# Counts stage of a four-layer graph network: TensorE's places loaded in four parts, behind twelve zero products

**Trace summary.** One profiled execution on the slowest core, in us unless ns is written; L12 is line 12 of the kernel. 1 busy time (PEld: TensorE's weight loads), 2 busy tenths in 40 slices (PEclk: granted clock), 3 DMA queues, 4 the chain that ended last, 5 costly groups with the idle time before them and its releaser, 6 DMA issues.

```text
span 1836.0 us, 65798 instructions
## 1 busy us (share of the span) xinstructions
PE 1469.8 (80%) x22729; PEld 1184.6 (65%) x22730; DVE 1334.2 (73%) x2995; ACT 580.1 (32%) x1406; POOL 795.4 (43%) x797
## 2 busy tenths in 40 slices
PE   3566559958888888888816994589999999999786
PEld 2355443327767776776616993589999999999623
DVE  8676665368888888888888997667777777777602
ACT  0255540015444445444413221022333233323200
POOL 0000000017777777777500000557777777777100
PEclk9555559979999999999867997799999999999887
DMA  1000005315555455545402441653333333333300
GB/s 35 4 0 0 0 30 204 141 32 119 119 115 119 117 117 119 116 118 116 94 11 67 140 140 31 224 194 93 94 94 94 92 94 95 91 92 93 130 19 12
DMA packets 208517, 166.03 MB, mean 90 GB/s; under 512 B 120437, under 2 KB 193666, under 8 KB 206437
## 3 DMA queue, kind: packets, MB, share of 16 engines
q1 hardware_dynamic: 143285, 79.69, 14.9%
q10 hardware_dynamic: 40176, 46.88, 9.6%
q0 software_dynamic: 25024, 39.04, 9.1%
HBM read 127.11 MB, written 37.44 MB: 90 GB/s over the span
## 4 chain that ended last, share of the span: by engine, by line
PE 52%; DMA 18%; DVE 15%; issue 7%; POOL 3%; SPq 2%; ACT 2%; DVEq 0%; POOLq 0%; ACTq 0%
PE ps L561 12%; DMA adj<-xl_table,idx 9%; PE ps L868 8%; DMA xl_rows<-adj 7%; PE ps L806 6%; PE ps L547 5%; PE ps L687 3%; POOL adj L491 3%; PE ps L890 3%; DVE low L1272 3%; PE ps L835 3%; PE ps L671 3%; PE ps L697 2%; ACT adj L946 1%; DMA low<-step_ids 1%
## 5 line engine op out<-in xcount | busy, mean ns | idle before, releaser
L491 POOL DMA_INDIRECT adj<-xl_table,idx x374 | 385.5, 1031 | 513.7 <-DMA idx<-srcI 400.6
L491 POOL DMA_INDIRECT adj<-a_table,idx x408 | 405.5, 994 | 397.7 <-DMA a_table<-adj 254.3
L561 PEld LDWEIGHTS ps<-low,adj 128*128 128x128 bf16 x13152 | 455.4, 99 | 83.9 <-issue 45.5
L561 PE MATMUL ps<-low,adj 128*128 128x64 bf16 x13152 | 489.9, 195 | 16.4 <-DVE adj L1324 14.4
L1324 DVE TENSOR_TENSOR adj<-low,adj 128x512 bf16<-128x512 f16 x1104 | 426.3, 417 | 15.8 <-DMA low<-step_ids 15.5
L547 PE MATMUL ps<-low 128*128 x3288 | 419.4, 208 | 0.0
L547 PEld LDWEIGHTS ps<-low 128*128 128x128 bf16 x3288 | 292.9, 99 | 5.0
L868 PE MATMUL ps<-low 128*128 128x128 f32 x1088 | 246.7, 309 | 0.0
L1540 DVE TENSOR_TENSOR low<-ps,adj 128x384 f32<-128x384 f32 x136 | 75.7, 557 | 147.3 <-PE ps L835 147.3
L671 PE MATMUL ps<-low 128*128 128x128 bf16 x768 | 109.2, 295 | 80.9 <-issue 59.3
L868 PEld LDWEIGHTS ps<-low 128*128 128x128 f32 x1088 | 165.2, 192 | 4.8
(11 more groups left out here) (312 smaller groups left out, 1864.3 us busy)
## 6 DMA issues: line engine op xcount, KB each, us to landing
low<-step_ids ACTq DMA_DIRECT2D x244, 160.0 KB
xl_rows<-adj SPq DMA_DIRECT2D x136, 128.0 KB
adj<-xl_rows SPq DMA_DIRECT2D x136, 128.0 KB, 2.1
adjacency<-adj SPq DMA_DIRECT2D x8, 2048.0 KB, 7.7
adj<-adjacency SPq DMA_DIRECT2D x8, 2048.0 KB, 10.5
low<-step_ids ACTq DMA_DIRECT2D x35, 192.0 KB
adj<-a_table,idx POOLq DMA_INDIRECT x408
adj<-xl_table,idx POOLq DMA_INDIRECT x374
```

The costliest lines, as they stand in the source:

```text
L491: pool.indirect_dma_start(dst(r, j), None, table[:, :], bass.IndirectOffsetOnAxis(idx[u][:, r * G + j:r * G + j + 1], 0)) \
L561: last = pe.matmul(kv[s % SLOTS][:, C:2 * C], ohS[s % SLOTS][:, b, :], table(part, b), start=b == 0 and part == 0, stop=b == NB - 1 and pa ...
```

**Starting point.**

| what | value |
|---|---|
| time of the profiled execution | 1837.75 us |
| span in the trace | 1836.0 us |
| mean granted TensorE clock, share of full speed | 0.882 |
| TensorE busy over the span | 1469.8 us (80%) |
| L671, counting products, x768 | 109.2 us busy, 295 ns each, 80.9 us idle before them |
| L1272, one-hots, x96 | 112.8 us busy, 1225 ns each, 55.6 us idle before them |
| L946, evictions, x97 | 99.5 us busy, 1025 ns each, 98.0 us idle before them |
| granted clock from 92 to 184 us | 0.50 |

**Computes.**

```python
attn = einsum('phd,phd->ph', nq[out_idx], nk[in_idx] + npos[kidx])
msg  = attn[:, :, None] * v[in_idx]
out  = segment_sum(msg, out_idx, num_segments=N)
out  = out.reshape(N, C) @ Wo + bo
...
x = layernorm(x + layer0(x)); x = layernorm(x + layer1(x)); x = layernorm(x + layer2(x)); x = layernorm(x + layer3(x))
```

**Modification.** Once PSUM has been cleared, TensorE makes twelve products of zeros (one row, 512 columns, bf16) into one bank before the first turn. The 32 places of a turn no longer come by one load at its head: 4 come there, 12 before the third product of the first step, 8 before the fifth product of the second step, and 8 before the fifth product of the third step. Products, one-hots, evictions and waits stay.

```diff
+BURST = 12
...
-            def count_edges(i):
+            def ring_slots(i, a, n):
 
                 _, slots = nc.values_load_multi_w_load_instructions(
-                    slotE[0:1, bass.ds(i * TURN_A, TURN_A)], engines=(mybir.EngineType.PE,), min_val=0,
+                    slotE[0:1, bass.ds(i * TURN_A + a, n)], engines=(mybir.EngineType.PE,), min_val=0,
                     max_val=(RING - 1) * P,
                     skip_runtime_bounds_check_because="masked to the ring where the table is made")
+                return list(slots)
+
+            loads = {2: (4, 12), 12: (16, 8), 20: (24, 8)}
+
+            def count_edges(i):
+
+                slots = ring_slots(i, 0, 4)
                 for u in range(AOPS):
                     done(pe, "adj_oh", i * AOPS + u)
                     done(pe, "adj_out", i * AOPS + u - 2)
                     for r in range(STA):
+                        if u * STA + r in loads:
+                            slots += ring_slots(i, *loads[u * STA + r])
                         e, j = divmod(r, GA)
                         last = pe.matmul(flat[:, bass.ds(slots[u * STA + r], P)], ohA[u][:, 2 * e, :, j],
                                          ohA[u][:, 2 * e + 1, :, j], start=False, stop=True, skip_group_check=True)
                     last.then_inc(S("adj_sum"), 1)
+            pe.wait_ge(S("ps_zero"), 1)
+            for k in range(BURST):
+                pe.matmul(ps[:, 0, :], zeros[0:1, 0:P], zeros[0:1, :], start=False, stop=True, skip_group_check=True)
             groups(pe, count_edges)
```

**Estimate beforehand.** TensorE's instruction stream was taken to bound the counts stage; added loads (14 to 58 us in 24 turns) with the burst made 18 to 62 us, taken as 48 us, hence 1880 us, range 1838 to 1905.

**After the run.** The edit cost 1.2% of the run time.

The changed kernel takes 1855.48 us (median of 4 runs, 1851.64 to 1859.72) against 1831.41 us for the kernel before in the same comparisons (1828.38 to 1833.65). The ratio is 1.0125, with a 95% interval of 1.0104 to 1.0146: it is slower by 24 us.

A forecast was written before the change was run, and what follows sets the result against it.

The forecast's parts named there:

- Loads block the stream: Counts stage, TensorE: a register load behind running products blocks the stream, so split loads do not hide; 0.6 to 2.4 us per turn.
- The price of one more load: Counts stage: each of three more loads per turn costs between 0.2 and about 0.8 us, 14 to 58 us in 24 turns.
- The burst: Twelve zero products ahead of the first counting product: 5.8 us less some 1.4 us of earlier waiting, about 4 us.
- A load behind running products blocks: Inferred from a later stage: a load of four in mid stream took 1.00 us, leaving weight loads idle for 1.19 us.
- The clock: Counting products on TensorE: the sequencer, not the array, spaces them, so a higher clock buys next to nothing.
- The other side: Counts stage: loads run beside queued products, gap 2.90 to about 0.7 us, some 2.2 us saved per turn, 1783 us; faster 0.2.

**Why the direction came true and the size did not.**

**The cause.** The kernel became 24 us slower because TensorE's sequencer runs register loads and products in one stream, and that stream sets the pace of the counts stage. Three loads more per turn cost 0.74 us: a turn went from 7.32 to about 8.06 us. With the split loads alone and no zero products the kernel took 1855.25 us against 1831.38 us, the whole slowdown; with the zero products alone 1838.57 us. With eight loads of four per turn instead of one of 32 it took 1874.28 us, and turns of 9.02 us. The price per further load is 0.74 / 3 = 0.25 us with three and 1.70 / 7 = 0.24 us with seven, and it is the same with all four loads at the head of the turn (turns of 8.06 us, 1854.84 us) as with three in mid step. So what was to be won, running the load behind products, did not happen: the gaps of a turn went from 2.90 us to 3.63 us.

**Loads block the stream: right.** The prediction took it that loads in mid step would not hide. In the changed kernel, from the second turn on, each leaves a gap in the weight loads: a load of 8 that lasts 0.592 us by 0.76 us, a load of 12 of about 0.85 us by 1.02 us.

**The price of one more load: wrong, and this is the step that failed.** The prediction put it between 0.2 and 0.8 us and leaned to the upper end: 48 us in all, of which 4 us were the burst, are 44 / 72 = 0.61 us for each of three further loads in 24 turns. The runs showed 0.25 us, close to the lower end. The upper end came from a load of four in a later stage, 1.00 us long, around which the weight loads stood idle for 1.19 us. That row was no measure for the counts stage. In the trace of the kernel before, the loads of that line last (min/median/max ns; the whole kernel, then from 410 to 894 us and from 900 to 1718 us):

```profile
L540 PEldq TENSOR_LOAD <-slotB x240: 330/338/1508, 410.2 to 1717.8; - x120
...
L540 PEldq TENSOR_LOAD <-slotB x68: 551/1096/1508, 410.2 to 894.1; - x68
...
L540 PEldq TENSOR_LOAD <-slotB x172: 330/336/1257, 900.4 to 1717.8; - x172
```

A load of this line, most of them of four values, took a median of 1096 ns in one stage and 336 ns behind it, and a load of four in the loop of the changed counts stage takes 331 to 341 ns. The line's median over the whole kernel, 338 ns, was the better guide. Worked out from rows of before, 32 values in 2132 ns and 4 in 338 ns make 64 ns per value and some 82 ns per load, which fits the loads of 8 and 12 in the changed kernel; the runs show (2.37 - 2.13) / 3 = 0.08 us for the load itself, 0.05 us for the address instruction, and 0.12 us in which the trace shows nothing. In the changed kernel the start of the last turn lies 177.45 us behind that of the second, against 161.14 us before: 16.3 us in 22 turns. The last turn, whose three loads now stand between its products, is 2.6 us longer, and the stretch from the first one-hot to the second turn, with the burst in it, 1.1 us. That is the 20.0 us by which the stage grew.

**"A load behind running products blocks", as the prediction put it, was too broad.** It stops the sequencer, not the array. While the array has products queued, the loads run beside them. In the first turn of the changed kernel the sequencer ran ahead during the zero products, and the turn's products came without a gap. The weight loads there:

```profile
92.19 0.15 PEld L686 LDWEIGHTS ps<-zeros 1*128 1x128 bf16 x1 [0.28 <-issue]
93.17 3.67 PEld L681 LDWEIGHTS ps<-low 128*128 128x128 bf16 x32 [0.84 <-issue]
97.43 0.23 PEld L681 LDWEIGHTS ps<-low 128*128 128x128 bf16 x2 [0.59 <-issue]
98.69 0.69 PEld L681 LDWEIGHTS ps<-low 128*128 128x128 bf16 x6 [1.03 <-issue]
```

and its register loads from 92 to 96 us:

```profile
L663 PEldq TENSOR_LOAD <-h x2: 592/592/593, 91.6 to 93.9; - x2
```

All four loads lie between 88.0 and 94.5 us. The last began at 93.9 us, after the first counting product, and the 32 weight loads still run through. From the second turn on the same loads tear gaps of 1.03 and 0.76 us. So the queue is empty then: the sequencer issues a product no faster than the array takes it. In the loop eight weight loads take 0.95 us, 0.119 us each; from the filled queue 32 took 3.67 us, 0.115 us each, at a granted clock of 0.50. In TensorE: Matmul & The Clock Gate, the table at its head, the Trainium skill gives TensorE a queue of 64 instructions; the first turn shows that a filled queue covers a load, but not how deep it is.

The trace of the kernel before showed both cases. In a later stage a load of 338 ns began at 1010.7 us, within 16 weight loads that run through from 1009.97 us:

```profile
1009.97 1.73 PEld L806 LDWEIGHTS ps<-low 128*73 128x73 f32 x16 [0.30 <-issue]
...
L540 PEldq TENSOR_LOAD <-slotB x1: 338/338/338, 1010.7 to 1010.7; - x1
```

The prediction had only the load with the gap of 1.19 us behind it.

**The clock: right.** The prediction held that a higher clock would buy next to nothing. The zero products gave no faster turns. With them alone a turn took 7.34 us. In the changed kernel the granted clock was 1.00 for a while after the burst and 0.50 later (stretch, length, busy PE, PEld, DVE, ACT, POOL, clock, DMA, GB/s):

```profile
98.00:100.00 2.00, 1.25 (x10) 1.07 (x10) 1.36 (x2) 1.32 (x2) 0.00 (x0) 1.00 0.00 0
...
107.00:108.00 1.00, 0.90 (x7) 0.71 (x7) 0.00 (x0) 0.00 (x0) 0.00 (x0) 0.50 0.00 0
```

The six weight loads behind the load of 12 took 0.69 us at 98.69 us, at 1.00, and 0.69 us at 106.99 us, at 0.50. By TensorE: Matmul & The Clock Gate, "Wait — 56ns, not 53.3ns?", of the Trainium skill the sequencer runs at 1.2 GHz whatever the array does. The equal times agree with a pace set there.

**The burst: a little too dear.** About 4 us was said; alone it delays the first product by 3.8 us (5.2 us behind the first one-hot instead of 1.4 us) and gives 0.7 us back, most of it in the first turn, so the stage grew by 3.1 us.

**The other side.** The prediction's other case, loads that run beside queued products, with gaps of 0.7 us and 1783 us in all, needed a queue that is not empty in the loop. The first turn showed this case and the loop did not, because there nothing fills the queue. No run filled it in every turn, so the 1783 us stay untested.

**What to carry to other kernels.**

Before a register load is split or moved behind products, ask whether the array has work queued when it comes: where products leave no faster than the sequencer issues them, the queue is empty, a load in mid step costs as much as one at the head, and each further load adds its fixed price, 0.25 us here. Fewer and larger loads are then cheaper: turns of 7.32, about 8.06 and 9.02 us with one, four and eight loads for the same 32 values. When a price is taken from another stage, look at its spread over the stages first: one row of 1.00 us stood against a median of 0.338 us on the same line.
